# Second attention: stack groups built one by one in the period before, first scores spread over the period, front part one batch further ahead

## The chip, the core and the metric

The kernel runs on one core of a Trainium2 chip. The metric is the device time of one execution in microseconds (us). The core has five engines that run their own instruction queues in order and wait for one another on semaphores: PE (TensorE, matmuls), DVE (VectorE), ACT (ScalarE), POOL (GpSimd) and SP (SyncE, which here only issues DMAs). Matmul results land in PSUM, which has 8 banks of 128 x 512 float32 values; DVE and ACT read them from there.

## What is computed

Two transformer layers in float32 on 16 batches of 256 rows with 128 features: attention, mixture of experts, attention, mixture of experts, each with a residual and a layer norm behind it. The change touches only the second attention:

```python
def _L1_attn_ref(x, w_dk, b_dk, w_dv, b_dv, w_uk, b_uk, w_uv, b_uv, w_o, b_o):
    c_k = x @ w_dk + b_dk
    c_v = x @ w_dv + b_dv
    k = c_k @ w_uk + b_uk
    v = c_v @ w_uv + b_uv
    ...                                  # 16 heads of 8 features
    q = _apply_rope(q, cos, sin)
    k = _apply_rope(k, cos, sin)
    attn = jnp.einsum('bhid,bhjd->bhij', q, k) * scale
    attn = jax.nn.softmax(attn, axis=-1)
    out = jnp.einsum('bhij,bhjd->bhid', attn, v)
    return out @ w_o + b_o
...
x = _layernorm(x + _L1_attn_ref(x, ...), axis=-1)
```

The input x of this attention is itself the layer norm of the first expert layer's output. It is finished here, batch by batch: the two expert rows of a token are loaded, weighed, added and normalised.

## The kernel before

The program runs five stages one after another: `attention0`, `routed0`, `attention1`, `routed1`, `final1`. The change is inside `attention1`, which also does the routing of the second expert layer and, at its end, two shared experts.

**Work of one batch, in three parts.** The *front part* makes the input: POOL's `weigh_rows` (L1724), DVE's `incoming_variances` and `incoming_rows`, PE's transposes `incoming`, ACT's copy, DVE's `incoming_low`; then PE's `latents` and `keys` with their copies on ACT, the rotation of q (`rotate_q_first`, `rotate_q_rest`), `values`, and the rotation of k. The *middle part* packs q and k so that a matmul of 128 rows gets float32 precision out of split operands: `stacks`, in four groups of four heads. For each group PE does four matmuls into a bank and ACT (groups 0 and 2, bank R0) or DVE (groups 1 and 3, bank R1) copies them masked to q_stk and k_stk. Then come the first scores, `first_scores` (PE, L1323, two matmuls a head), whose only use is the row maximum that `maxima` on DVE (L1871) takes of each head. `negate` turns the 16 maxima round, PE transposes them (L1331) and DVE copies them into the tile a_mt (L1883). The *last part* computes the transposed scores of two heads at a time (`scores(t)`, L1338 and L1341, eight times), ACT's exp, and four groups of `outputs`. Behind it a tail divides by the row sums (`tail_heads`), projects (`tail_columns`, `tail_project`), adds the residual, normalises (`tail_rows`, `variances`, `normalise`, `tail_store`) and routes the rows (`router`, `route`, `ranks`, `slots`, POOL's scatters).

**Order.** All queues are written out by hand in a function `batches(i, routed)` for each engine, two batches a call. `batches(0)` and the last call are unrolled and a loop stands between them. In period n the kernel does the last part of batch n, the tail of batch n-1, the routing of batch n-2, the middle part and the rotation of batch n+1, and the front part up to the keys of batch n+2. In one period the stack groups come at t = 2 and 3 and all 16 first scores at t = 4 to 7, alternating between banks R0 and R1. R0 and R1 also serve the tail. PSUM has no bank free: four hold the transposed scores (ST), one the outputs (PV), one everything small (MISC). The time of a period is that between two copies into a_mt, because `scores(0)` waits for it.

## Time and profile before

| | |
|---|---|
| three runs | median 1727.14 us (1725.19 to 1736.2) |
| profiled execution | 1723.3 us, of which its span 1721.3 us |
| PE (matmul) busy | 1440.0 us, 84% |
| DVE busy | 1125.6 us, 65% |
| ACT busy | 868.7 us, 50% |
| POOL busy | 649.2 us, 38% |
| 256 maxima, L1871 | 166.6 us of DVE, 686 ns each |
| 512 matmuls of first scores, L1323 | 125.0 us of PE, 42.4 us idle before them, mostly for a_mx |

Busy time is not work at full speed: matmuls are pipelined and their ends are modelled, so the distance from the start of one to the start of the next is the better measure of its cost. Names are those of tiles: a_mx holds the maxima, a_o the divided outputs, a_nrm the normalised rows, a_qk_h and a_qk_l the rotated q and k in two parts, a_yw the weighed rows. "PEclk" is the granted clock of PE as a share of 2.4 GHz.

### The profile page before, as it was taken

The page shows a single profiled execution, that of the slowest core. Times are in us where ns is not written, and L with a number is a line of the kernel's source. Part 1 is how long each engine was busy: PE and PEld are TensorE (multiplying, and loading weights), DVE is VectorE, ACT ScalarE, POOL GpSimd, SP SyncE. Part 2 cuts the span into 40 slices and gives each one's busy share as a digit, 9 for nine tenths or more (in the row PEclk, how much of TensorE's full clock was granted, in tenths as well). Part 3 has the DMA queues.
Part 4 walks back from the last instruction along what each step waited for, and adds up shares of the span by engine and source line. Part 5 has one row for each costly group of instructions (what it writes and reads, how often), then busy time and mean ns, then how long its engine had stood idle before and what let it go on. Part 6 is the DMA issues. An engine that isn't in the chain of part 4 may idle for free. (4 is left out here: it accounts for less than half of the span.)

```text
span 1721.3 us, 35747 instructions
## 1 busy us (share of the span) xinstructions
PE 1440.0 (84%) x10839; PEld 1161.8 (67%) x10840; DVE 1125.6 (65%) x3482; ACT 868.7 (50%) x2311; POOL 649.2 (38%) x978
## 2 busy tenths in 40 slices
PE   5999999999999992999964788888888889989960
PEld 4777777777777771888853566666666666759950
DVE  4777776777777772666644677777787677473326
ACT  3656665666666660555531345444544454763313
POOL 1344445444444442233321222333234333325652
PEclk9999999999999995999985699899989999999985
DMA  6102020202202000111116011021010300013314
GB/s 207 64 19 69 18 69 22 72 28 72 68 19 69 19 9 23 43 46 46 47 39 245 7 63 64 13 69 49 32 63 19 113 6 12 9 32 86 92 54 142
DMA packets 59985, 96.27 MB, mean 56 GB/s; under 512 B 11140, under 2 KB 49412, under 8 KB 57432
## 3 DMA queue, kind: packets, MB, share of 16 engines
q1 hardware_dynamic: 50632, 76.47, 14.2%
q0 software_dynamic: 8864, 18.43, 3.2%
q8 instruction: 30, 0.49, 0.1%
q10 hardware_dynamic: 432, 0.66, 0.1%
q14 instruction: 27, 0.22, 0.0%
HBM read 75.01 MB, written 61.60 MB: 79 GB/s over the span
## 5 line engine op out<-in xcount | busy, mean ns | idle before, releaser
L1593 ACT ACTIVATE a_prob<-psum 128x1024 f32<-128x1024 f32 x128 | 131.8, 1030 | 206.6 <-PE psum L1341 206.4
L362 POOL TENSOR_TENSOR a_prob<-a_prob,a_rl 128x128 f32<-128x128 f32 (+1 forms) x258 | 125.1, 505 | 255.3 <-DVE a_rl L447 255.0
L250 ACT ACTIVATE a_prob<-psum,a_nmx 128x128 f32<-128x128 f32 (+1 forms) x516 | 212.1, 423 | 12.2 <-DVE a_nmx L442 12.2
L1871 DVE TENSOR_REDUCE a_mx<-psum 128x2 f32<-128x512 f32 x256 | 166.6, 686 | 31.1 <-PE psum L1323 30.4
L276 ACT ACTIVATE a_probt<-psum 128x768 f32<-128x768 f32 x128 | 103.7, 810 | 118.3 <-PE psum L639 118.3
L1323 PE MATMUL psum<-a_k_stk,q_stk 128*128 128x256 f32 x512 | 125.0, 357 | 42.4 <-DVE a_mx L1871 36.0
L1323 PEld LDWEIGHTS psum<-a_k_stk,q_stk 128*128 128x128 f32 x512 | 87.4, 222 | 78.1 <-DVE a_mx L1871 64.0
L441 DVE TENSOR_REDUCE a_nmx<-psum 128x2 f32<-128x256 f32 x130 | 55.1, 424 | 119.1 <-PE psum L592 119.1
L771 POOL DMA_INDIRECT yt<-m_yrow,m_dest x71 | 68.0, 957 | 158.1 <-DVE m_yrow L922 158.1
L1338 PE MATMUL psum<-a_mt,a_pick 128*128 128x512 f32 x256 | 118.4, 462 | 0.5 <-DVE a_mt L1883 0.5
L639 PE MATMUL psum<-ident,a_prob 128*128 128x128 f32 x768 | 106.4, 275 | 14.2 <-DVE a_prob L451 14.0
L1341 PEld LDWEIGHTS psum<-q_stk,a_k_stk 128*128 128x128 f32 x512 | 107.3, 210 | 13.5
L1341 PE MATMUL psum<-q_stk,a_k_stk 128*128 128x256 f32 x512 | 110.5, 300 | 0.0
L250 ACT ACTIVATION_READ_ACCUMULATOR a_prob<-psum,a_nmx 128x1 f32 x516 | 108.5, 210 | 0.0
L96 PE MATMUL psum<-a_xt_h,a_wqk_h 128*128 128x256 f32 x262 | 87.8, 335 | 23.1 <-DVE a_xt_l L426 16.3
L288 ACT ACTIVATE a_ot<-psum,a_bias 128x256 f32<-128x256 f32 x128 | 61.1, 478 | 87.5 <-PE psum L665 87.5
L639 PEld LDWEIGHTS psum<-ident,a_prob 128*128 128x128 f32 x768 | 86.3, 141 | 19.5 <-issue 16.4
L989 POOL DMA_INDIRECT yt<-m_yrow,m_dest x78 | 74.6, 957 | 63.4 <-DVE m_yrow L1075 44.5
L1770 POOL DMA_INDIRECT xs<-a_nrm,a_idx x64 | 64.3, 1005 | 87.0 <-DVE a_idx L1961 72.3
L442 DVE TENSOR_REDUCE a_nmx<-psum 128x2 f32<-128x512 f32 x130 | 88.4, 680 | 0.0
L1865 DVE TENSOR_TENSOR q_stk<-psum,a_in_head 128x1024 fp32r<-128x1024 f32 x32 | 39.2, 1224 | 70.7 <-PE psum L1312 70.7
L356 POOL DMA_INDIRECT xs<-a_nrm,a_idx x64 | 64.7, 1012 | 52.2 <-issue 49.8
(345 smaller groups left out, 4302.4 us busy)
## 6 DMA issues: line engine op xcount, KB each, us to landing
xs<-in_fill SPq DMA_DIRECT2D x144, 264.0 KB, 4.3
a_stage<-in_w SPq DMA_DIRECT2D x16, 384.0 KB, 4.1
m_xrow<-xs SPq DMA_DIRECT2D x39, 132.0 KB, 2.3
m_xrow<-xs SPq DMA_DIRECT2D x71, 66.0 KB, 1.8
a_yin<-yt SPq DMA_DIRECT2D x16, 256.0 KB, 2.8
f_yin<-yt SPq DMA_DIRECT2D x8, 512.0 KB, 4.0
yt<-m_yrow,m_dest POOLq DMA_INDIRECT x149, 2.2
a_xin<-in_x SPq DMA_DIRECT2D x17, 128.0 KB, 2.1
```

Of the source, the lines that this page charges most:

```text
L96: nc.tensor.matmul(out, wh, xh, start=start, stop=False)
L250: last = nc.scalar.activation(prob[:, slot, h, at], S[:, 2 * slot + h, at], ACT.Exp, bias=nmx[:, slot, q, h:h + 1], accum_out=lsum[:, slot ...
L276: nc.scalar.activation(probt[:, hp % 2], PT[:, :, 0:SW], ACT.Copy).then_inc(pt_done, 1)
L362: last = nc.gpsimd.tensor_tensor(prob[:, slot, 0, at], prob[:, slot, 0, at], rl[:, slot, 0, q:q + 1].to_broadcast(prob[:, slot, 0, at].sha ...
L442: nc.vector.reduce_max(nmx[:, slot, 1, :], S[:, 2 * slot:2 * slot + 2, P:SW], AX.X, negate=True).then_inc(nmx_done, 1)
L639: last = nc.tensor.transpose(PT[:, h, t * P:(t + 1) * P], prob[:, hp % 2, h, t * P:(t + 1) * P], g.ident[:])
L989: nc.gpsimd.indirect_dma_start(g.yt, bass.IndirectOffsetOnAxis(ap=dest[:, j % YSLOTS, h:h + 1], axis=0), yrow[:, j % YSLOTS, h, :], None). ...
L1323: last = nc.tensor.matmul((R0, R1)[h % 2][:, q * T:(q + 1) * T], q_stk[:, p, h, q * P:(q + 1) * P], k_stk[:, p, h // HG, :], start=True, s ...
L1338: nc.tensor.matmul(out.rearrange("p (k q) -> p k q", k=QB), pick[:, h:h + 1].to_broadcast([P, P]), mt[:].unsqueeze(1).to_broadcast([P, QB, ...
L1341: last = nc.tensor.matmul(out[:, k * T:(k + 1) * T], k_stk[:, p, h // HG, k * P:(k + 1) * P], q_stk[:, p, h, :], start=False, stop=k == QB ...
L1593: nc.scalar.activation(prob[:, k % 2, 2 * (t % 2):2 * (t % 2) + 2, :], ST[:, 2 * (t % 2):2 * (t % 2) + 2, :], ACT.Exp, scale=SCALE).then_i ...
L1871: nc.vector.reduce_max(mx[:, :, h:h + 1], (R0, R1)[h % 2].rearrange("p (q k) -> p q k", q=QB), AX.X).then_inc(mx_done, 1)
```

## The change

Everything keeps its arithmetic and its instructions; what moves is when they are issued, and into which bank.

- The front part, with both rotations, runs one batch further ahead: period n now starts batch n+3 and rotates batch n+2. Values stay with batch n+1, so the latents of v are double-buffered (`vlat`).
- Stack groups 0, 1 and 2 of batch n+2 are built in period n, at t = 3, 5 and 6, and group 3 at the start of period n+1. All four go through bank R1.
- The 16 first scores of batch n+1 are spread over t = 0 to 7 of period n. Twelve use R0; heads 4, 9, 13 and 15 use R1. a_mt is double-buffered.
- More is done before the first period (batch 1 up to its stack group 2, batch 2 up to its keys), and the last two calls of `batches` are unrolled instead of one.

Tiles and the loads of SP (rows of batch n+4 asked for once those of batch n+2 are weighed):

```diff
-    lat = sb("lat", [P, 2, T])
+    klat, vlat = sb("klat", [P, T]), sb("vlat", [P, 2, T])
-    mt = sb("mt", [P, T], F32R)
+    mt = sb("mt", [P, 2, T], F32R)
+    IN_R1 = (4, 9, 13, 15)
```

```diff
+            for m in (2, 3):
+                sp.wait_ge(yw_done, m - 1)
+                rows_of(m, m % 2)
...
-                        sp.wait_ge(yw_done, n + 1)
-                        rows_of(n + 2, half)
+                    if within(n + 4):
+                        sp.wait_ge(yw_done, n + 3)
+                        rows_of(n + 4, half)
```

PE:

```diff
-            def first_scores(h, p, n):
-
-                if h == 0:
-                    pe.wait_ge(stack_act, n * 2)
-                    pe.wait_ge(stack_dve, n * 2)
-                if h >= 2:
-                    pe.wait_ge(mx_done, n * H1 + (h - 1 - H1))
...
+            def heads(p, n, *wanted):
+
+                for h in wanted:
+                    if h % HG == 0:
+                        pe.wait_ge((stack_act, stack_dve)[h // HG % 2], n * 2 - 1 + h // (2 * HG))
+                    before = [b for b in range(h) if (b in IN_R1) == (h in IN_R1)]
+                    if before:
+                        pe.wait_ge(mx_done, n * H1 - H1 + before[-1] + 1)
+                    first_scores(h, p, R1 if h in IN_R1 else R0)
...
+                    second, turned, fresh = within(n + 1), within(n + 2), within(n + 3)
+                    first = lambda *wanted: heads(1 - p, n + 2, *wanted) if second else None
...
+                            if second:
+                                pe.wait_ge(mx_done, n * H1 + H1)
+                                stack(3, R1)
                             pe.wait_ge(mt_done, n + 1)
...
+                        if t == 2:
                             if routed:
                                 pe.wait_ge(lg_done, n - 1)
-                            tail_columns(n + 1)
+                            tail_columns(n + 1, R1)
                             if routed:
                                 router_rows(n - 1, PV)
+                            first(2)
+                        if t == 3:
+                            first(3)
+                            if routed:
+                                pe.wait_ge(lt_done, n - 1)
+                            outputs(0, p, n)
...
+                            tail_project(columns_of(n - 1), n + 1)
+                            first(4)
+                            if turned:
+                                pe.wait_ge(q_split, n + 3)
+                                pe.wait_ge(k_split, n + 3)
+                                pe.wait_ge(mx_done, n * H1 + H1 + 5)
+                                stack(0, R1)
+                        if t == 4:
                             pe.wait_ge(rt_done, n + 1)
                             tail_rows(n + 1)
+                            first(5)
...
                         if t == 5:
+                            if routed:
+                                pe.wait_ge(rk_done, n - 1)
+                            outputs(1, p, n)
+                            first(6)
+                            if turned:
+                                pe.wait_ge(stack_act, n * 2 + 5)
+                                stack(1, R1)
+                            first(7)
+                        if t == 6:
                             tail_store(1 - p, n + 1)
...
+                            first(8)
+                            if turned:
+                                pe.wait_ge(stack_dve, n * 2 + 5)
+                            first(9, 10)
+                            if turned:
+                                pe.wait_ge(mx_done, n * H1 + H1 + 10)
+                                stack(2, R1)
+                        if t == 7:
+                            outputs(2, p, n)
+                            if fresh:
+                                pe.wait_ge(nt_done, n + 1)
+                                incoming(n + 4)
+                            first(11, 12)
+                            if fresh:
+                                pe.wait_ge(rx_done, n + 4)
+                                latents(columns_of(n + 3), n + 4)
+                            if turned:
+                                pe.wait_ge(stack_act, n * 2 + 6)
+                            first(13, 14, 15)
+                    if fresh:
+                        keys(columns_of(n + 3), n + 4)
                     outputs(NGR - 1, p, n)
-                    if within(n + 1):
+                    if second:
                         maxima(n + 2)
...
-            with pe.Fori(1, B // 2 - 1) as i:
+            with pe.Fori(1, B // 2 - 2) as i:
                 batches(i, True)
+            batches(B // 2 - 2, True)
             batches(B // 2 - 1, True)
```

POOL, where `weigh_rows` and the rotation now stand behind the scatters:

```diff
+                    if within(n + 4):
+                        weigh_rows(n + 4, half, i * 16 + 48)
+                    if routed:
                         pool.wait_ge(scattered, n * SCATTERS - SCATTERS)
+                    if within(n + 3):
+                        pool.wait_ge(rx_done, n + 4)
+                        rotate_x(columns_of(n + 3), n + 4, n + 5)
+                        rotate_k(n + 4)
```

DVE:

```diff
+                    if second:
+                        stacks(3, 1 - p, n + 2)
+                    maximum(0)
+                    if turned:
+                        rotate_q_rest(n + 3)
+                    maximum(1)
+                    if turned:
+                        dve.wait_ge(turn_ps, n + 3)
+                    if second:
                         values(1 - p, n + 2)
+                    if turned:
+                        rotate_k(n + 3)
+                    if fresh:
+                        incoming_variances(n + 4)
                     tail_heads(n + 1)
+                    maximum(2)
                     if routed:
                         route_rows(n - 1, PV)
+                        route(p, n - 1)
+                    maximum(3, 4)
+                    if fresh:
+                        incoming_rows(n + 4)
+                    variances(n + 1)
+                    maximum(5)
...
+                    if turned:
+                        maximum(6)
+                        stacks(1, p, n + 3)
+                        maximum(7)
+                    else:
+                        maximum(6, 7)
+                    normalise(1 - p, n + 1)
+                    maximum(8, 9)
+                    tail_store(columns_of(n - 1), n + 1)
+                    maximum(10, 11)
+                    if fresh:
+                        incoming_low(columns_of(n + 3), n + 4)
+                    maximum(12, 13, 14, 15)
+                    if second:
+                        negate(n + 2)
+                    if fresh:
+                        rotate_q_first(n + 4)
+                    if second:
+                        turned_maxima(1 - p, n + 2)
```

**PE behind tail_heads.** The next rows are from PE's queue, in the looped body, from the wait for a_o on. L1367 are the transposes of a_o (`tail_columns`), L1399 those of the router, L1338 and L1341 scores(2). Before:

```order
L1476 REGISTER_ALU
L1367 MATMUL psum<-ident,a_o 128x128 x2
L1399 MATMUL psum<-ident,a_lgt 128x8 x2
L1440 ISA
L1338 MATMUL psum<-a_mt,a_pick 128x512
L1341 MATMUL psum<-q_stk,a_k_stk 128x256 x2
L1338 MATMUL psum<-a_mt,a_pick 128x512
L1341 MATMUL psum<-q_stk,a_k_stk 128x256 x2
L1373 MATMUL psum<-a_ot,a_wu 128x256
```

The same place after the change, where scores(2) are the first four rows, L1373 is `tail_columns`, L1405 the router's, and L1319 a first score of one head:

```order
L1344 MATMUL psum<-a_mt,a_pick 128x512
L1347 MATMUL psum<-q_stk,a_k_stk 128x256 x2
L1344 MATMUL psum<-a_mt,a_pick 128x512
L1347 MATMUL psum<-q_stk,a_k_stk 128x256 x2
L1373 MATMUL psum<-ident,a_o 128x128 x2
L1405 MATMUL psum<-ident,a_lgt 128x8 x2
L1330 REGISTER_ALU
L1319 MATMUL psum<-a_k_stk,q_stk 128x256 x2
```

scores(2) moved ahead of the wait for a_o, and the first scores of head 2 now stand behind `tail_columns`.

**PE at t = 7.** Before the change the transposes of incoming rows (L1391) and an output group (L1351) stood at t = 6, between first scores (L1323) two heads at a time:

```order
L1323 MATMUL psum<-a_k_stk,q_stk 128x256 x2
L1321 REGISTER_ALU
L1323 MATMUL psum<-a_k_stk,q_stk 128x256 x2
L1389 REGISTER_ALU
L1391 MATMUL psum<-ident,a_rows 128x128 x2
L1346 REGISTER_ALU
L1351 MATMUL psum<-a_prob,a_v 32x256 x8
L1321 REGISTER_ALU
L1323 MATMUL psum<-a_k_stk,q_stk 128x256 x2
L1321 REGISTER_ALU
```

After it, from scores(7) on (L1357 outputs 2, L1397 the incoming rows, L1319 heads 11 and 12):

```order
L1344 MATMUL psum<-a_mt,a_pick 128x512
L1347 MATMUL psum<-q_stk,a_k_stk 128x256 x2
L1344 MATMUL psum<-a_mt,a_pick 128x512
L1347 MATMUL psum<-q_stk,a_k_stk 128x256 x2
L1353 REGISTER_ALU
L1357 MATMUL psum<-a_prob,a_v 32x256 x8
L1395 REGISTER_ALU
L1397 MATMUL psum<-ident,a_rows 128x128 x2
L1330 REGISTER_ALU
L1319 MATMUL psum<-a_k_stk,q_stk 128x256 x2
L1330 REGISTER_ALU
L1319 MATMUL psum<-a_k_stk,q_stk 128x256 x2
```

Head 11 follows scores(7), outputs 2 and the incoming rows in one block.

**DVE at the start of a period.** Before, from the copy into a_mt on: the rest of the rotation of q (a_rq), then the values:

```order
L1843 TENSOR_TENSOR a_rq<-a_xsin,a_xcos 128x256
L86 ISA
L1844 CAST a_qk_h<-a_rq 128x256
L86 REGISTER_ALU
L1845 TENSOR_TENSOR a_qk_l<-a_rq,a_qk_h 128x256
L1857 TENSOR_TENSOR a_v<-psum,a_buv 128x32x8
L1838 TENSOR_TENSOR a_ksin<-psum,a_sin 128x256
```

After: stack group 3, the maximum of head 0, the rotation and the maximum of head 1 (the values are the next row):

```order
L1955 TENSOR_TENSOR q_stk<-psum,a_in_head 128x1024
L1957 CAST a_k_stk<-psum 128x256
L1960 ISA
L1961 TENSOR_REDUCE a_mx<-psum 128x2
L1930 REGISTER_ALU
L1931 TENSOR_TENSOR a_rq<-a_xsin,a_xcos 128x256
L86 ISA
L1932 CAST a_qk_h<-a_rq 128x256
L86 REGISTER_ALU
L1933 TENSOR_TENSOR a_qk_l<-a_rq,a_qk_h 128x256
L1960 REGISTER_ALU
L1961 TENSOR_REDUCE a_mx<-psum 128x2
```

Two maxima and a stack group now stand ahead of the values and of everything behind them.

## Rows read from the trace of the kernel before

**Rows 1.** Windows, one period and its slow stretch: us, busy by engine, PEclk

```profile
1197.00:1230.00 33.00, 27.82 (x205) 21.45 (x205) 24.61 (x71) 16.13 (x30) 11.12 (x19) 0.95 0.26 82
1216.00:1219.00 3.00, 3.00 (x11) 2.73 (x12) 2.69 (x7) 0.48 (x1) 0.61 (x1) 0.50 0.00 0
```

**Rows 2.** Waits, 1000 to 1400 us: us in total, times, longest

```profile
PE psum L1323 <- DVE a_mx L1871: 28.8, 17, 2.4
PE psum L1367 <- DVE a_o L1892: 23.6, 12, 2.4
...
DVE q_stk L1865 <- PE psum L1312: 53.6, 24, 4.0
DVE a_mx L1871 <- PE psum L1323: 22.0, 35, 0.8
```

**Rows 3.** Tile a_mt: one copy a batch, ns min/median/max, first and last start

```profile
L1883 DVE CAST a_mt<-psum x16: 411/412/413, 964.3 to 1463.9; 32x256 fp32r<-32x256 f32 x16
```

**Rows 4.** DVE timeline, three of these copies: start, us, instruction, idle before

```profile
1027.06 0.41 DVE L1883 CAST a_mt<-psum 32x256 fp32r<-32x256 f32 x1 [0.39 <-PE psum L1331]
...
1401.60 0.41 DVE L1883 CAST a_mt<-psum 32x256 fp32r<-32x256 f32 x1 [0.15 <-PE psum L1331]
...
1434.85 0.41 DVE L1883 CAST a_mt<-psum 32x256 fp32r<-32x256 f32 x1 [0.23 <-PE psum L1331]
```

**Rows 5.** PE timeline, second half of one period

```profile
1220.63 0.39 PE L1338 MATMUL psum<-a_mt,a_pick 128*128 128x512 f32 x1
...
1221.56 1.09 PE L1323 MATMUL psum<-a_k_stk,q_stk 128*128 128x256 f32 x4
1222.55 0.43 PE L1391 MATMUL psum<-ident,a_rows 128*128 128x128 f32 x2
1222.91 1.07 PE L1351 MATMUL psum<-a_prob,a_v 128*32 128x256 f32 x16
1223.91 0.74 PE L1323 MATMUL psum<-a_k_stk,q_stk 128*128 128x256 f32 x4
1224.48 0.40 PE L1338 MATMUL psum<-a_mt,a_pick 128*128 128x512 f32 x1
...
1229.39 0.40 PE L1331 MATMUL psum<-ident,a_mh 128*32 128x128 f32 x2
```

**Rows 6.** DVE timeline of the same period

```profile
1199.35 0.41 DVE L1857 TENSOR_TENSOR a_v<-psum,a_buv 128x256 f32<-128x256 f32 x1
...
1201.77 0.49 DVE L1892 TENSOR_TENSOR a_o<-psum,a_rs 128x128 f32<-128x128 f32 x2
...
1208.90 1.23 DVE L1865 TENSOR_TENSOR q_stk<-psum,a_in_head 128x1024 fp32r<-128x1024 f32 x1 [1.53 <-PE psum L1312]
...
1210.38 0.17 DVE L1943 MAX8 a_top<-a_lt 128x8 f32<-128x8 f32 x1
...
1211.55 0.49 DVE L1917 BATCH_NORM_STATS2 a_cstats<-a_res 128x6 f32<-128x128 f32 x2
...
1213.35 2.57 DVE L1871 TENSOR_REDUCE a_mx<-psum 128x2 f32<-128x512 f32 x4
...
1224.45 0.69 DVE L1871 TENSOR_REDUCE a_mx<-psum 128x2 f32<-128x512 f32 x1 [0.84 <-PE psum L1323]
...
1229.82 0.41 DVE L1883 CAST a_mt<-psum 32x256 fp32r<-32x256 f32 x1 [0.39 <-PE psum L1331]
```

**Rows 7.** Tile a_qk_h, DVE: the same cast on q (a_rq) and on k (a_rk)

```profile
L1844 DVE CAST a_qk_h<-a_rq x16: 294/1014/1019, 927.2 to 1435.9; 128x256 fp32r<-128x256 f32 x16
...
L1844 DVE CAST a_qk_h<-a_rk x16: 293/294/294, 930.2 to 1437.9; 128x256 fp32r<-128x256 f32 x16
```

**Rows 8.** POOL timeline, start of the same period

```profile
1197.12 1.22 POOL L1728 TENSOR_TENSOR a_yw<-a_yin,a_pr 128x512 f32<-128x512 f32 x1
```

**Rows 9.** PE, then DVE, timeline ahead of the first period

```profile
938.00 1.20 PE L1323 MATMUL psum<-a_k_stk,q_stk 128*128 128x256 f32 x4 [1.74 <-DVE a_k_stk L1867]
...
952.86 4.33 DVE L1927 TENSOR_SCALAR a_rows<-a_res,a_cmv,a_crstd 128x128 f32<-128x128 f32 x2 [0.82 <-POOL a_crstd L1740]
```

321 lines of the change are left out of this document (167 added, 154 removed).

## Prediction

> **What bounds the kernel now.** I read the windows first, then the waits of one engine, then timelines of one batch period, because the change touches only the second attention, a stage of 16 batches between about 905 and 1500 us. "Period" is the time from one copy into a_mt to the next, since the scores of a batch cannot start before its copy. The 16 copies start at 964.3 to 1463.9 us [rows 3], 33.3 us apart on average. In one 33 us period the vector engine (DVE) is busy 24.61 and TensorE (PE) 27.82, a figure that counts overlaps of pipelined matmuls; added up by start-to-start distances PE's work is about 24.2 us [rows 1]. So no engine is full: the period is a chain handed back and forth. The waits show its links [rows 2]: PE waits for maxima (2.4 us, once a period) and for a_o (2.4), DVE waits 53.6/24 = 2.2 us for each stack group and up to 0.8 for a first score. ACT and POOL have slack.
>
> Durations at the full clock are start-to-start. PE: scores of two heads 0.93, transposes of incoming rows 0.36, one output group 1.0, two unstalled first scores 0.57, so 0.28 each [rows 5]; a stack group of four matmuls is taken as 0.47. DVE: a maximum 0.63 in a row of four, and it starts 0.54 after its first matmul [rows 5, 6]; one stack group 1.5; route 1.17; the two variance groups behind it 1.8, so 0.9 each; from the values to the end of a_o 2.9 [rows 6]. The end of the period is transposes, 0.43 to the copy, 0.41 copy [rows 5, 6]. These are used in a walk through the new order, time 0 being the end of the copy.
>
> **First half of the new period.** DVE builds stack group 3 (to 1.5), maximum 0 (2.3), the rest of the q rotation, maximum 1 after PE's first(1) (4.3), values, k rotation, then the variances of the batch ahead and tail_heads. The cast to a_qk_h takes 1014 ns on q and 294 on k [rows 7]; on q it runs beside weigh_rows on POOL [rows 8]. The two neighbours of that cast are stretched likewise, 2.8 us against 1.15 in all. In the new order POOL waits for the variances at this point, so I take 1.15, a gain of 1.6. The Trainium skill (SBUF — State Buffer, "Who interferes with whom") says that a DVE instruction with two SBUF inputs and a POOL instruction that reads SBUF block one another, the second to issue waiting out the first; it would still bite wherever weigh_rows lands now, which is weighed below. The rest: 4.3 + 2.9 + 0.9 for the variances = a_o done at 8.1, later than today's 5.4, although the contention is gone. PE, whose scores(2) end at 6.6, waits 1.6 for it.
>
> Behind a_o, PE must do tail_columns, router_rows and only then first(2), while DVE's next item is maximum 2: 0.14 + 0.34 + 0.22 + 0.54 = 1.24 of idle DVE, to 9.3. Route ends at 11.35, maximum 3 at 12.0. first(4) stands behind outputs 0 and the projection, so maximum 4 ends at 13.3 (0.6 idle), and PE's stack(0) waits 1.0 for it. tail_rows follow stack(0) and scores(4), so the variances start at 15.15 (1.0 idle) and maximum 5 ends at 16.7. PE waits 0.6 for slots, does outputs 1, then first(6): maximum 6 starts at 18.6 (1.3 idle).
>
> **Second half.** Maximum 6, stack group 1, maximum 7 and normalise end at 22.1; PE has waited 1.6 for nrm with first(8) and first(9) queued behind that wait. Maxima 8 and 9 end at 24.2, after 0.85 idle; stack(2) waits for maximum 9. Then PE does stack(2), scores(7), outputs 2 and incoming, 0.47 + 0.95 + 1.0 + 0.36, before first(11). DVE has finished maximum 10 at 25.1 and sits until 27.6: 2.5 us, the largest stall. Heads 11 and 12 share one bank, so PE's first(12) waits for maximum 11 (28.3). Latents, first(13) to first(15) and their maxima end at 32.2. PE finishes keys and outputs 3 at 33.1, transposes, and the copy ends at 33.95.
>
> DVE's idle adds up to 9.4 us against today's 33 - 24.6 = 8.4, which eats most of the 1.6 that its work falls by. The old stalls, 2.2 at each stack group and 2.4 before the third maximum, are gone, but single-bank hand-overs and PE blocks standing ahead of a first score take their place. So the walk gives 33.95 against 33.25 for an undisturbed period today (1401.60 to 1434.85 [rows 4]): no gain. I trust it to 1 us either way. Outer bounds of the period: 29.3 if half of the 9.4 idle proves unnecessary, 36 if a half-clock stretch falls on the chain (below).
>
> Periods 0 and 1 carry no routing: without route, slots and ranks the walk gives 32.8 each. Period 13 loses the incoming front part (31.6) and period 14 all rotation and stacks too (27.0). Today these cost 62.8 together, 33.25 and 29.05 [rows 3, 4]. Periods 2 to 12 cost 1401.60 - 1027.06 = 374.5, or 34.05 each, 0.8 above the undisturbed one. That surplus comes from stretches in which PE's granted clock is 0.50, 1.2 GHz instead of 2.4 [rows 1].
>
> **What is added ahead of the first period.** Today first scores start at 938.0 and the first copy ends at 964.7 [rows 3, 9]. PE works there at half clock. New order: the rows of batch 1 come first, variances 0.9, power 0.7, rows 1.3, transposes 0.7, so first scores start 3.6 later. Latents and keys of batch 1 are cut in between maxima, 1.3 and 1.5 of PE plus hand-overs to ACT and DVE: the maxima end at 959.5, where today they end at 951.2. Negation, both rotations and the copy bring 963.4. Then, still before scores(0), stack groups 0 to 2 of batch 1 go one after another through bank R1 (three times 0.9 of PE, 2.0 of ACT, 1.6 of DVE, to 969.9) and the whole front part of batch 2 follows: variances, power, rows, transposes, latents, keys and xsin with ACT between, 9.2 us, to 979.1. Against that, the 4.33 us that incoming_rows cost beside POOL's casts [rows 9] are no longer there; the figures above already take 1.3 for it. Sum: 979.1 - 964.7 = +14.4. Bounds are +9 if the front part overlaps the stacks better and +18 if the casts on POOL still stretch the rows. No wait on memory is added: the rows of each batch are asked for two periods ahead, as are the weights.
>
> **Sum.** 14.4 before the loop; periods 0 and 1: 2 x 32.8 - 62.8 = +2.8; periods 2 to 12: 11 x 33.95 - 374.5 = -1.1; the same clock surplus kept, 11 x 0.8 = +8.8, because PE's waits are shorter but more, and its work is now on the chain; periods 13 and 14: -1.7 - 2.1 = -3.8. Together +21.1 on the profiled execution's own 1723.3: 1744.4. The median of the runs stands 3.8 above that execution, so 1748. About 1% (17 us) is what a measurement of this kernel can tell from no change.
>
> **Rivals.**
> *The pipeline works* (0.13). What speaks for it: DVE needs only 24 us a period, and stack groups, 2.2 us of waiting each, are now asked for early. With P for the period, all terms together are 15 P - 496.9, so it turns faster than today below P = 33.1, and by 1% below 32.0. That needs 2 us of the walk's idle to be wrong, above all the 2.5 before maximum 11. At P = 31 the change is -32, time 1695. Against: each of these stalls is fixed by the order of instructions on PE.
> *Full clock* (0.20). The longest PE wait falls from 2.4 to 1.6, so no slow stretch appears: 1748 - 8.8 = 1739.
> *The clock falls every period* (0.15). Between 20.6 and 24.3 PE works only about 1.2 of 3.7 us, much as today ahead of the slow stretch. A slow stretch then covers scores(7), outputs 2 and incoming, right on the chain: 2.3 us of work costs nearly twice, +1.95 in each of 15 periods instead of the surplus: 1748 - 9 + 29 = 1768. The Trainium skill (TensorE: Matmul & The Clock Gate, "A second HAM failure mode: psum-queue depth-cycling") describes just this: many small idles between matmul groups make the clock swing between its two levels; by that rule this case is the likelier one.
> *POOL collides with the negation* (0.07). weigh_rows now runs behind keep_rows and the scatters, and with rotate_x fills POOL from about 27.8 to 33.4, where DVE negates the maxima from SBUF at 32.2. One POOL instruction of up to 1.2 [rows 8] could hold it, 0.4 of which PE's outputs 3 hide: +0.8 in 15 periods, 1760. It is the State Buffer page's rule from above that would do this.
> *The walk with the surplus* (0.45), my forecast, own range 1738 to 1758.
>
> Faster by over 1%: 0.13. Slower by over 1% (above 1744.4): two thirds of the forecast's cases, 0.29, plus 0.15 and 0.07, 0.51. Within: 0.36. The range leaves out the first rival and takes in the last three: 1724 to 1771, its low end a period 0.6 us under the full-clock walk with 5 less ahead of it.
>
> **What would show it.** Right: first copy's end near 979; copies 33.5 to 35 apart in the loop; a DVE wait of 2 to 2.5 before one maximum a period, for PE L1319, just ahead of incoming_low; the q cast at 294 ns; PE waiting 1.6 for a_o and for nrm. Wrong: copies under 32 apart with DVE waits on first scores under 4 us a period, or a first copy before 974. A slow clock stretch at the end of each period instead of its middle would show the third rival.

## The result, and the profile of the changed kernel

| | before | changed |
|---|---|---|
| median | 1730.74 us (1724.12 to 1739.41) | 1745.25 us (1738.88 to 1749.07) |
| ratio | | 1.0076, 95% interval 1.005 to 1.0103 |
| profiled execution, of which its span | 1723.3, 1721.3 | 1739.2, 1737.3 |
| DVE, PE busy | 1125.6, 1440.0 us | 1097.2, 1419.6 us |
| periods 2 to 12 together | 374.5 us | 375.5 us |

Slower by 0.76%: within the 1% that the forecast counted as no change, though the interval of the ratio excludes 1. The forecast was 1748.

The copies into a_mt are the markers of the periods. In the DVE timeline of the changed kernel (start, us, instruction, idle before it and what ended it) they answer to [rows 4]; two come from the prologue and the first periods:

```profile
960.73 0.41 DVE L1972 CAST a_mt<-psum 32x256 fp32r<-32x256 f32 x1
...
976.99 1.22 DVE L1955 TENSOR_TENSOR q_stk<-psum,a_in_head 128x1024 fp32r<-128x1024 f32 x1
...
1009.01 0.41 DVE L1972 CAST a_mt<-psum 32x256 fp32r<-32x256 f32 x1 [0.40 <-PE psum L1337]
...
1213.28 0.41 DVE L1972 CAST a_mt<-psum 32x256 fp32r<-32x256 f32 x1 [0.40 <-PE psum L1337]
...
1248.05 0.41 DVE L1972 CAST a_mt<-psum 32x256 fp32r<-32x256 f32 x1 [0.40 <-PE psum L1337]
```

The first copy no longer starts the loop: three stack groups and a whole front part stand behind it, and stack group 3, the first work of period 0, starts at 976.99. Behind it, in us from copy to copy, come 33.79 (period 1), then 33.90, 34.80, 33.96, 33.88, 33.94, 34.77, 33.95, 33.86, 33.94, 34.78, 33.72 (2 to 12), 33.25 and 27.44. Periods 2 to 12 do the same work and are called the looped periods here, although in the changed kernel the last of them is already unrolled. Eight of these eleven take 33.7 to 34.0, as walked; the other three have a slow clock stretch.

The period that starts at 1213.28, same view:

```profile
1221.17 0.49 DVE L1981 TENSOR_TENSOR a_o<-psum,a_rs 128x128 f32<-128x128 f32 x2
1222.90 0.69 DVE L1961 TENSOR_REDUCE a_mx<-psum 128x2 f32<-128x512 f32 x1 [1.24 <-PE psum L1319]
...
1226.28 0.69 DVE L1961 TENSOR_REDUCE a_mx<-psum 128x2 f32<-128x512 f32 x1 [0.71 <-PE psum L1319]
...
1228.95 0.50 DVE L1989 BATCH_NORM_STATS2 a_stats<-psum 128x6 f32<-128x128 f32 x2 [1.47 <-PE psum L1385]
...
1232.30 0.69 DVE L1961 TENSOR_REDUCE a_mx<-psum 128x2 f32<-128x512 f32 x1 [1.11 <-PE psum L1319]
...
1236.46 1.29 DVE L1961 TENSOR_REDUCE a_mx<-psum 128x2 f32<-128x512 f32 x2 [0.77 <-PE psum L1319]
...
1242.35 0.69 DVE L1961 TENSOR_REDUCE a_mx<-psum 128x2 f32<-128x512 f32 x1 [3.62 <-PE psum L1319]
```

The seven rows are the end of a_o and the stalls that the walk named, before maximum 2, maximum 4, the variances, maxima 6, 8 and 11. This period is one of the three with a slow stretch; in the other eight the last wait is 2.44 to 2.46 instead of 3.62. The waits of PE and DVE from 1040 to 1440 us (total, times, longest) answer to [rows 2]:

```profile
DVE a_mx L1961 <- PE psum L1319: 86.5, 85, 3.6
PE psum L1319 <- DVE a_mx L1961: 25.1, 46, 0.9
DVE a_stats L1989 <- PE psum L1385: 18.4, 12, 2.1
PE psum L1391 <- DVE a_nrm L1999: 15.1, 12, 1.3
PE psum L1373 <- DVE a_o L1981: 14.4, 12, 1.4
```

DVE's 53.6 us for stack groups are gone, but its wait for first scores grew from 22.0 in 35 pieces to 86.5 in 85. PE's longest wait fell from 2.4 to 1.4. Tile a_qk_h, as in [rows 7], now shows the cast on q at the speed of the one on k:

```profile
L1932 DVE CAST a_qk_h<-a_rq x16: 293/294/295, 926.5 to 1421.3; 128x256 fp32r<-128x256 f32 x16
...
L1932 DVE CAST a_qk_h<-a_rk x16: 293/294/297, 929.5 to 1424.2; 128x256 fp32r<-128x256 f32 x16
```

And three windows (us, busy by engine with instructions, PEclk, DMA): a stretch of the loop, and inside it the slow stretch of the same period.

```profile
1040.00:1440.00 400.00, 316.57 (x2411) 242.22 (x2412) 276.91 (x837) 191.09 (x350) 129.74 (x215) 0.99 0.14 47
```

```profile
1237.80:1240.60 2.80, 2.80 (x11) 2.44 (x10) 0.93 (x2) 1.53 (x5) 1.94 (x3) 0.51 0.15 48
```

Before, the window 1000 to 1400 us:

```profile
1000.00:1400.00 400.00, 337.26 (x2414) 261.67 (x2418) 299.03 (x827) 191.47 (x357) 134.40 (x214) 0.92 0.16 52
```

The mean granted clock in the loop rose from 0.92 to 0.99.

### The profile page after: what moved, and what is told of

It reads as the page before. It is cut to its first block and busy times, and to the rows that moved or that the text cites. A ratio compares the mean times of both kernels' runs of the same rounds, so it can differ in the third digit from the quotient of the medians.

```text
span 1737.3 us, 35622 instructions
## 1 busy us (share of the span) xinstructions
PE 1419.6 (82%) x10839; PEld 1141.2 (66%) x10840; DVE 1097.2 (63%) x3482; ACT 871.4 (50%) x2311; POOL 645.7 (37%) x978
## 5 line engine op out<-in xcount | busy, mean ns | idle before, releaser
L1961 DVE TENSOR_REDUCE a_mx<-psum 128x2 f32<-128x512 f32 x256 | 173.0, 689 | 121.3 <-PE psum L1319 120.9
L1319 PE MATMUL psum<-a_k_stk,q_stk 128*128 128x256 f32 x512 | 116.7, 323 | 36.1 <-DVE a_mx L1961 35.9
L1319 PEld LDWEIGHTS psum<-a_k_stk,q_stk 128*128 128x128 f32 x512 | 78.9, 198 | 58.8 <-DVE a_mx L1961 44.9
L1344 PE MATMUL psum<-a_mt,a_pick 128*128 128x512 f32 x256 | 109.3, 427 | 0.8 <-DVE a_mt L1972 0.5
L1347 PEld LDWEIGHTS psum<-q_stk,a_k_stk 128*128 128x128 f32 x512 | 99.5, 194 | 12.0
L1347 PE MATMUL psum<-q_stk,a_k_stk 128*128 128x256 f32 x512 | 104.6, 287 | 0.0
L1658 ACT ACTIVATE q_stk<-psum,a_in_head 128x256 fp32r<-128x256 f32 x128 | 50.1, 475 | 70.4 <-PE psum L1313 70.4
L356 POOL DMA_INDIRECT xs<-a_nrm,a_idx x64 | 64.7, 1011 | 52.4 <-issue 49.9
L661 PE MATMUL psum<-a_probt,a_v 128*64 128x256 f32 x512 | 84.0, 407 | 0.0
```

The source lines that it names most:

```text
L661: nc.tensor.matmul(out[:, 0:T], v[:, hp % 4, 0, at], probt[:, hp % 2, h, 0:T], start=True, stop=False)
L1319: last = nc.tensor.matmul(bank[:, q * T:(q + 1) * T], q_stk[:, p, h, q * P:(q + 1) * P], k_stk[:, p, h // HG, :], start=True, stop=True)
L1344: nc.tensor.matmul(out.rearrange("p (k q) -> p k q", k=QB), pick[:, h:h + 1].to_broadcast([P, P]), mt[:, p].unsqueeze(1).to_broadcast([P, ...
L1347: last = nc.tensor.matmul(out[:, k * T:(k + 1) * T], k_stk[:, p, h // HG, k * P:(k + 1) * P], q_stk[:, p, h, :], start=False, stop=k == QB ...
L1961: nc.vector.reduce_max(mx[:, :, h:h + 1], bank.rearrange("p (q k) -> p q k", q=QB), AX.X).then_inc(mx_done, 1)
```

## The experiments

Each kernel ran beside the kernel before on the same chip, with 4 to 10 executions of the kernel under test, and each ratio is to that one. "Slow" counts, of the eleven looped periods, those with a stretch at half clock, read from windows of 0.5 us. "Period" is the distance of two copies into a_mt in a looped period without such a stretch, or, in brackets, where there is none, with one only; in the kernels built on the one before it is that of a period with an odd number, for a reason that is given below. "Mean" is the mean of the eleven. The last three columns come from one profiled execution each.

| kernel | built on | median | ratio (95%) | slow | period | mean |
|---|---|---|---|---|---|---|
| before | | 1726.42 to 1731.85 | 1 | 11 | (33.25) | 34.05 |
| changed | | 1745.25 | 1.0076 | 3 | 33.9 | 34.14 |
| e1_head11 | changed | 1739.87 | 1.0081 (1.0042 to 1.012) | 2 | 33.9 | 34.14 |
| e2_head2 | changed | 1747.02 | 1.0083 (1.0051 to 1.0116) | 5 | 33.85 | 34.38 |
| e3_weigh_back | changed | 1738.99 | 1.0077 (1.0043 to 1.011) | 3 | 33.9 | 34.15 |
| e8_var_late | changed | 1740.52 | 1.0068 (1.0041 to 1.0096) | 11 | (34.15) | 34.20 |
| e9_in_early | changed | 1744.6 | 1.008 (1.0052 to 1.0108) | 3 | 33.9 | 34.28 |
| e10_both | changed | 1740.92 | 1.0079 (1.0055 to 1.0102) | 9 | 33.1 | 33.93 |
| e11_in_first | changed | 1735.25 | 1.0023 (0.9989 to 1.0057) | 10 | 33.3 | 34.04 |
| e12_in_first_var | changed | 1720.78 | 0.9927 (0.9894 to 0.9959) | 4 | 32.5 | 32.93 |
| e4_weigh_late | before | 1717.28 | 0.9936 (0.9914 to 0.9959) | 11 | (33.3) | 34.06 |
| e5_fill | before | 1700.8 | 0.9845 (0.98 to 0.9889) | 4 | 31.07 | 32.05 |
| e6_split_wait | before | 1706.86 | 0.9851 (0.9819 to 0.9884) | 11 | (31.85) | 32.65 |
| e7_fill_wait | before | 1673.3 | 0.9662 (0.9632 to 0.9691) | 2 | 29.77 | 30.34 |

### Where does the 1.6 us of the q cast go? e3, e4, e6

**e3_weigh_back** puts `weigh_rows` of the changed kernel back to the start of POOL's period (and the rows of batch 3 out of the prologue):

```diff
+                        weigh_rows(n + 3, 1 - half, (i + half) * 16 + 32)
...
-                    if within(n + 4):
-                        weigh_rows(n + 4, half, i * 16 + 48)
```

> The changed kernel with POOL's weigh_rows put back to the start of the period, beside the rotation of q on DVE (the rows asked for and weighed are the same). Theory (the two contend and the chain to a_o sets the first half): the q cast goes from 294 to about 1000 ns, a_o ends 1.6 us later, and so does the period: 33.9 to about 35.3, +20 us in all. Rival (the first half has slack): the cast gets longer and the period stays within 0.4 us.

The time did not move: ratio 1.0077, period 33.9. That is the number of the rival, but the cast did not get longer, so neither case was tested. In one period POOL's timeline, and DVE's, show why:

```profile
1210.10 1.04 POOL L1805 TENSOR_TENSOR a_yw<-a_yin,a_pr 128x512 f32<-128x512 f32 x1
1211.22 0.74 POOL L1810 TENSOR_TENSOR a_ysum<-a_yw 128x256 f32<-128x256 f32 x1
```

```profile
1210.67 1.23 DVE L1953 TENSOR_TENSOR q_stk<-psum,a_in_head 128x1024 fp32r<-128x1024 f32 x1
...
1213.19 0.29 DVE L1930 CAST a_qk_h<-a_rq 128x256 fp32r<-128x256 f32 x1
```

In those two us DVE now copies stack group 3 out of PSUM, unstretched, and the cast comes after POOL's two instructions have ended. The expectation took the start of POOL's period for what matters; it is the overlap with the cast.

**e4_weigh_late** does the converse on the kernel before: `weigh_rows` behind the scatters, one batch further ahead.

```diff
-                    if within(n + 2):
-                        weigh_rows(n + 2, half, i * 16 + 32)
...
+                    if within(n + 3):
+                        weigh_rows(n + 3, 1 - half, (i + half) * 16 + 32)
```

> The kernel before with only POOL's weigh_rows moved behind the scatters, one period ahead, and the loads of rows one batch earlier. Theory (the change's one true gain is the contention it removes): the q cast falls to 294 ns, a_o ends 1.5 us earlier, the period goes from 33.25 to about 31.8, about -20 us in all. Rival: stack groups and exps set the first half, and the period stays within 0.4 us of 33.25.

The cast took 294 ns, but the gain was half of the 20 us expected, 11 by the medians, and none of it lies in the looped periods: 34.06 on average against 34.05. Periods 0 and 1, without routing, took 30.24 and 29.19 instead of 31.92 and 30.88, but they also lost a slow stretch each, so that the 1.7 is not the cast's alone. In the others POOL reached its product of x and cosine late, and DVE's rotation waited for it (waits, 1000 to 1400 us) and then ran its first product beside it in 0.94 us instead of 0.40:

```profile
DVE a_rq L1849 <- POOL a_xcos L1715: 7.7, 10, 0.9
```

**e6_split_wait** leaves `weigh_rows` in place and makes POOL wait until the rotation has been split, which is all that it needs:

```diff
+                    if within(n + 1):
+                        pool.wait_ge(k_split, n + 2)
                     if within(n + 2):
                         weigh_rows(n + 2, half, i * 16 + 32)
```

> The kernel before with one wait added: POOL starts weigh_rows only when the rotation of k is done (k_split), so that it no longer runs beside the rotation of q, and still ahead of rotate_x of the next batch. Theory (contention on the chain to a_o, 1.6 us): q cast 294 ns, PE waits about 0.6 instead of 2.3 us for a_o, period 33.25 to about 31.8, -20 us in all. Rival (weighing late as in the run before this one gained nothing in the loop because the first half does not set the period): 0 to -5.

The expectation was met: 22 us by the medians of that comparison, and periods of 31.84 and 31.95 (5 and 3) instead of 33.25, each with one slow stretch; on average the looped periods are 1.4 shorter too. PE's wait for a_o shrank as expected, against 23.6, 12, 2.4 in [rows 2]:

```profile
PE psum L1367 <- DVE a_o L1894: 8.8, 13, 1.2
```

So the contention was worth 1.4 us a period on the path, and one added wait buys it. The changed kernel got rid of it too. That its looped periods still take 34.14 on average, against 32.65, says what the new order costs beside a kernel without that contention: 1.5 us a period.

### What do the waits for stack groups cost? e5, e7

**e5_fill** fills DVE's wait for the first stack group of the kernel before with route and the variances of the incoming rows:

```diff
                         route_rows(n - 1, PV)
+                        route(p, n - 1)
+                    if within(n + 2):
+                        incoming_variances(n + 3)
                     if within(n + 1):
                         stacks(1, 1 - p, n + 2)
                         stacks(3, 1 - p, n + 2)
```

(the same lines are taken out behind the stacks.)

> The kernel before with only DVE's order changed: route and the incoming variances stand ahead of stack groups 1 and 3 instead of behind them, in the 2.6 us in which DVE waits for PE. Theory (the waits for stack groups can be filled without building them a period sooner): maximum 0 starts about 1.9 us earlier, the period is about 31.4, about -26 us in all. Rival (the first scores then wait for PE's outputs 1 and for exps): under -8 us.

27 us by the medians, 26 were expected. DVE's wait for stack groups fell from 53.6, 24, 4.0 to

```profile
DVE q_stk L1865 <- PE psum L1312: 34.5, 26, 2.2
```

This is the stall that the change goes after with double buffers, a deeper pipeline and a rewritten order; a few moved lines of DVE take the part of it that was on the path. The 2.2 us a period are not the stall alone: the slow stretch that every period of before has, 16 to 23 us behind the copy, is gone too. No run parts the two, but in e7, where periods 9 and 10 have a stretch at that place, they take only 0.3 more than the like periods without one. Four periods of e5 have a stretch at another place, 7 to 12 us behind the copy; there it costs 1.5 (33.54 against 32.02 and 32.65 against 31.07). **e7_fill_wait** has both edits.

> Both on the kernel before: route and incoming variances ahead of the stack groups on DVE, and the wait on POOL. Theory: the gains are on one chain and add up, period 31.07 to about 29.6, -45 to -48 us against the kernel before, about 1680. Rival: once route fills the wait for a stack group, an earlier a_o only lengthens that wait, and the pair gives what the first alone gives, about 1700.

The two add up, and more: 0.9845 times 0.9851 is 0.970, and 0.9662 was measured, 56 us less than before where 45 to 48 were expected. It is the best version, and by the two ratios 4% under the changed kernel. Its undisturbed periods take 29.76 to 30.00 when their number is odd, but 30.83 to 30.94 in periods 4, 6, 8 and 12.

**The longer even periods** are not the clock's doing, and they stand in the kernel before as well: period 10 takes 34.17, its neighbours 33.24, all with one slow stretch at about the same place. Their ends differ most, in the negation of the maxima on DVE (first and third instruction; period 9, then period 10), with POOL's rotation of the next batch beside it in period 10:

```profile
1297.04 0.18 DVE L1876 TENSOR_SCALAR a_mh<-a_mx 128x32 fp32r<-128x32 f32 x1
1297.34 0.19 DVE L1878 TENSOR_TENSOR a_mh<-a_nmx,a_mh 128x32 fp32r<-128x32 f32 x1
...
1330.78 0.76 DVE L1876 TENSOR_SCALAR a_mh<-a_mx 128x32 fp32r<-128x32 f32 x1
...
1331.65 0.69 DVE L1878 TENSOR_TENSOR a_mh<-a_nmx,a_mh 128x32 fp32r<-128x32 f32 x1
```

```profile
1330.77 0.73 POOL L1709 TENSOR_TENSOR a_x<-xth,xtl 128x256 f32 x1 [1.52 <-DMA xs<-a_nrm,a_idx]
1331.58 0.72 POOL L1712 TENSOR_TENSOR a_xcos<-a_x,a_cos 128x256 f32<-128x256 f32 x1
```

In period 9 POOL starts on these two only at 1297.53, when the negation is over. So the kernel before has a second contention, of 0.9 to 1.1 us in a period that it hits; e7 keeps it. In the changed kernel these instructions take 0.17 to 0.19 in every period. No run removes this contention alone.

### What holds the period of the changed kernel? e1, e2, e9, e11

**e1_head11** attacks the largest stall: head 11 goes to PE ahead of outputs 2, head 12 ahead of the incoming rows.

```diff
+                            first(11)
                             outputs(2, p, n)
+                            first(12)
                             if fresh:
                                 pe.wait_ge(nt_done, n + 1)
                                 incoming(n + 4)
-                            first(11, 12)
```

> The changed kernel with one thing moved: PE issues first scores of head 11 straight after scores(7), ahead of outputs 2, and head 12 ahead of the incoming transposes. Theory (the order of PE fixes the stalls): the DVE wait of 2.5 us before maximum 11 falls to about 1, the undisturbed period from 33.9 to about 32.6, the whole by about 15 x 1.2 = 18 us, to about the time of the kernel before. Rival (PE's own work behind it, latents, keys and outputs 3, ends the period): the wait falls but the period stays at 33.9 and the time moves by under 4 us.

The rival had the number right, not the reason. DVE's wait before maximum 11 fell from 2.44 to 1.1, but it then stood 1.6 before the next `incoming_low` (xtl), and the period stayed 33.9. PE waited for the same tile, where no wait was expected:

```profile
PE psum L96 <- DVE xtl L2023: 13.7, 11, 1.3
```

**e2_head2** was the control, head 2 ahead of `tail_columns` and behind the wait for a_o.

```diff
+                            pe.wait_ge(o_done, n + 1)
+                            first(2)
                             ...
                             tail_columns(n + 1, R1)
                             if routed:
                                 router_rows(n - 1, PV)
-                            first(2)
```

> The changed kernel with first(2) put ahead of tail_columns on PE, behind the wait for a_o. Theory (a wait counts only if nothing later hides it): the DVE wait before maximum 2 falls from 1.24 to about 0.7 us, but maximum 4 still waits for PE's first(4), so the period stays at 33.9 within 0.2. Rival (every stall of DVE adds to the period): -0.5 us a period, -8 in all.

As expected, nothing: period 33.85. The wait before maximum 2 fell to 0.67, and that before maximum 4 grew from 0.71 to 1.22.

**e9_in_early** takes e1 and puts the incoming rows ahead of outputs 2 as well.

```diff
                             first(11)
+                            if fresh:
+                                pe.wait_ge(nt_done, n + 1)
+                                incoming(n + 4)
                             outputs(2, p, n)
                             first(12)
```

> The changed kernel with PE's last block in the order: first score of head 11, incoming transposes, outputs 2, head 12, latents. Head 11 alone ahead of outputs 2 gained nothing: DVE's wait before its maximum went, but PE then waited 1.3 us for xtl, because the incoming transposes came later. Theory (the end of the period is one chain over both, and both have to be early): PE's wait for xtl falls under 0.3 us, DVE's wait before maximum 11 stays under 1.2, the undisturbed period falls from 33.9 to about 32.9, 12 to 15 us in all, to a ratio near 1.000. Rival (the wait moves on to the maxima of heads 12 and 13, which share banks with what stands ahead of them): the wait for xtl goes but the period stays above 33.5, at most 5 us.

Missed again. PE now did the incoming transposes 1.3 us sooner in its block and still waited 1.3 us for xtl; period 33.9. Neither PE's nor DVE's queue shows the reason. ACT's does (timeline, in the period that starts at 1218.73):

```profile
1244.04 1.57 ACT L1659 ACTIVATE q_stk<-psum,a_in_head 128x256 fp32r<-128x256 f32 x4 [1.88 <-PE psum L1313]
1245.48 0.40 ACT L1660 ACTIVATE a_k_stk<-psum 128x256 fp32r<-128x256 f32 x1
1245.74 1.05 ACT L1665 ACTIVATE a_prob<-psum 128x1024 f32<-128x1024 f32 x1
1246.64 0.42 ACT L1670 ACTIVATE a_osb<-psum 128x256 f32<-128x256 f32 x1
1246.91 0.43 ACT L1686 ACTIVATE xth<-psum 128x256 f32 x1
```

PE's transposes had run from 1245.00 to 1245.38. The copy that DVE and then PE wait for stands in ACT's queue behind 2.0 us of stack copies for group 2, an exp and an output copy, and starts 1.5 us after its input is there. ACT is 48% busy, and for these 1.5 us it is what the chain waits for. Periods 13 and 14 agree: they have no incoming rows, so this copy is missing, and there e1's edit did gain, 32.04 instead of 33.25 (a slow stretch in both) and 26.67 instead of 27.44.

**e11_in_first** moves that copy ahead of the stack copies, with PE's transposes right behind stack(2), DVE's `incoming_low` ahead of maximum 11, and PE's latents ahead of outputs 2.

```diff
                                 stack(2, R1)
+                            if fresh:
+                                pe.wait_ge(nt_done, n + 1)
+                                incoming(n + 4)
                         if t == 7:
+                            first(11)
                             ...
+                                latents(columns_of(n + 3), n + 4)
                             outputs(2, p, n)
+                            first(12)
```

```diff
                             tail_store(columns_of(n - 1), n + 1)
+                            if within(n + 3):
+                                incoming(columns_of(n + 3), n + 4)
                             if within(n + 2):
                                 stacks(2, p, R1, n + 3)
```

> The changed kernel with the front part of the batch ahead pulled out of the last block on three engines: PE does the incoming transposes right behind stack group 2, ACT copies them before its 2.0 us of stack copies instead of behind these, exp(7) and an output copy, DVE does incoming_low before maximum 11, and PE does head 11 and the latents before outputs 2. Theory (the end of the period was held by ACT's queue: stack copies 2.0, exp 1.0, output copy 0.4, and only then the incoming rows, for which DVE and PE waited 1.6 and 1.3 us): PE's wait for xtl goes, its block from scores(7) to the transposes of the maxima runs nearly without waits, the period falls from 33.9 to about 32.3, 20 to 25 us in all, ratio about 0.994. Rival (the wait only moves, as it did twice: to the copies of the latents or of group 2's stack for head 13): the period stays above 33.3, under 8 us. If the granted clock falls under 0.96 over 1040 to 1440 us, that part of the gain is lost to it.

PE's wait for xtl is gone; DVE still waits 1.4 for xth, off the path as far as the period shows. Where like is set beside like, the gain is there, though smaller than expected: period 2, without a slow stretch in either kernel, takes 33.30 instead of 33.90, and period 1 takes 31.58 instead of the 32.54 of e9. (Periods 13 and 14 show nothing new: 32.20 and 26.70, as in e1.) The edit moves work on three engines at once, so the 0.6 is not shown to be the ACT copy's alone. But periods 3 to 12 take 34.05 to 34.16, and each of them has a slow stretch. In one of them (windows of the 14 us before it, and of it):

```profile
1220.00:1234.00 14.00, 10.85 (x88) 8.10 (x86) 9.52 (x35) 7.35 (x13) 2.54 (x8) 1.00 0.00 0
1234.80:1237.80 3.00, 3.00 (x13) 2.80 (x13) 1.30 (x3) 1.21 (x4) 2.08 (x4) 0.50 0.14 45
```

Three of the 3.4 us at the lower clock, over stack(2), the incoming rows and scores(7): the third rival of the forecast, which the changed kernel shows in 3 looped periods of 11 and this one in 10.

### What does the clock do to a gain? e8, e10, e12

**e8_var_late** brings the end of a_o forward in the changed kernel: `incoming_variances` go behind route, and POOL counts before its power.

```diff
-                    if fresh:
-                        incoming_variances(n + 4)
                     tail_heads(n + 1)
                     maximum(2)
                     if routed:
                         route_rows(n - 1, PV)
                         route(p, n - 1)
+                    if fresh:
+                        incoming_variances(n + 4)
```

> The changed kernel with the incoming variances behind route instead of ahead of tail_heads on DVE (and POOL's power behind its counts to match). Theory (the variances placed there delay a_o and all behind it): a_o 0.9 us earlier, maximum 4 then waits for PE only, period 33.9 to about 33.2, -10 us in all. Rival: PE's tail block hides it, period unchanged.

PE's wait for a_o fell from 1.4 at most to 0.5, and the looped periods take 34.0 to 34.4. Each has a slow stretch, in this one from 1238.5 on:

```profile
1225.00:1238.00 13.00, 9.66 (x80) 7.18 (x79) 9.24 (x34) 7.01 (x13) 3.33 (x9) 1.00 0.00 0
1238.50:1241.50 3.00, 2.92 (x12) 2.44 (x10) 1.11 (x3) 1.50 (x5) 2.18 (x3) 0.50 0.13 45
```

**e10_both** is e9 with the edit of e8, **e12_in_first_var** is e11 with it.

> The same, and the variances of the batch ahead behind route as well (alone they made a_o 0.7 us earlier a period and gave nothing, and PE's granted clock was 0.50 for about 3 us in every period, over scores 7 and outputs 2). Theory (two independent delays, of which the clock had eaten the first): if the clock keeps at 0.99 over the periods, 0.7 us a period less than the other kernel of this call, ratio near 0.993, period 32.2. Rival (the idle time of PE ahead of stack(2) sets the clock, whatever stands behind it): the granted clock again 0.95 over 1040 to 1440 us, a stretch at 0.50 in every period, and the period no shorter than that of the other kernel, ratio 1.000 or above.

> The same, with the variances of the batch ahead behind route as well. Theory: now 0.7 us a period less than the other kernel of this call, ratio about 0.988. Rival (the clock): as in both earlier kernels with this edit the granted clock falls to 0.50 in every period for about 3 us, 0.95 to 0.96 over 1040 to 1440 us, and the period is no shorter than the other kernel's.

e10 behaved as its rival said in nine looped periods, about 34.1 each. But two have no slow stretch, and they take 33.12 and 33.11, against 33.9 of e9: the edit is worth 0.8 a period, and a slow stretch, which costs 1.0, hid it. For e12 the rival was wrong. Seven of its looped periods have no slow stretch, five of these take 32.45 to 32.6 (the other two, 2 and 11, 32.82 and 33.10), and it is 11 us faster than before by the medians (1040 to 1440 us):

```profile
1040.00:1440.00 400.00, 329.91 (x2493) 252.75 (x2491) 287.32 (x852) 194.44 (x361) 133.23 (x219) 0.98 0.14 47
```

33.9 less 0.6 (e11's one clean looped period) less 0.8 (e10) is 32.5: the two delays were independent. Why the clock stays up in seven periods of e12, in one of e11 and in none of e8 was not found; a stretch costs more than either edit gives. The counts are from one profile each, but the mean clock of the whole kernel, in every execution, bears them out: 0.936 to 0.941 in the changed kernel, 0.929 to 0.934 in e8, 0.930 to 0.936 in e10 and e11, 0.938 to 0.942 in e12.

## Why the prediction was right, and where it was not

The median came out within 3 us of the forecast, and most of the steps behind it are borne out, but the nearness is in part luck. The change itself was forecast at 21.1 and measured at 14.5 by the medians and 15.9 by the profiled executions. Slower by over 1% was given 0.51 and did not come; within 1% was given 0.36 and did. By terms, on the profiled executions:

| term | predicted | measured |
|---|---|---|
| ahead of period 0 | +14.4 | 976.9 - 964.7 = +12.2 |
| periods 0 and 1 | +2.8 | 32.5 + 33.8 - 62.8 = +3.5 |
| periods 2 to 12 undisturbed | -1.1 | 11 x 33.9 - 374.5 = -1.6 |
| clock surplus in them | +8.8 | 375.5 - 372.9 = +2.6 |
| period 13 | -1.7 | 33.25 - 33.25 = 0 |
| period 14 | -2.1 | 27.44 - 29.05 = -1.6 |
| sum | +21.1 | +15.1 |

The first measured figure is the end of the front part, 976.9, just ahead of stack group 3, against the end of the copy before. The last copy into a_mt starts 15.1 later, the span is 16.0 longer. The median of the runs stands 6.1 above the profiled execution, where 3.8 was added; that gave 2.3 back by chance. Two slips of the working bore on nothing that came: "a first copy before 974" was named as a sign of being wrong, and the first copy did start at 960.73, but the working itself puts that copy's end at 963.4 and means the start of scores(0), 979.1. And 15 P - 496.9 leaves out the clock surplus of 8.8; with it the pipeline pays below P = 32.5, not 33.1.

**The walk.** Predicted 33.95, measured 33.9. Copy to the end of a_o: 8.1 against 8.0. Idle before maximum 2: 1.24 and 1.24. Maximum 4, 0.6 and 0.71; variances, 1.0 and 1.47; maximum 6, 1.3 and 1.11; maximum 8, 0.85 and 0.77; maximum 11, 2.5 and, where the clock holds, 2.44. PE's wait for a_o and for nrm, 1.6 each, came out at 1.2 and 1.3. The q cast fell to 294 ns. Thus the stalls named, at single-bank hand-overs and behind blocks of PE, stand where the walk put them, row by row.

**What the walk did not say.** It called the 2.5 us before maximum 11 the largest stall, and the first rival hung on it "above all". e1 took most of it away and gained nothing in the looped periods: a stall's size was read as its worth. The path at that place ran through ACT (stack copies, exp, output copy, then xth), an engine that the forecast had dismissed with "ACT and POOL have slack". The walk counted ACT's copies as latencies and never as a queue. The size of the period came out right all the same, because the two chains take nearly equal times: xtl starts 28.5 us behind the copy in the changed kernel, where head 11 is late, and 28.8 in e1 and e9, where ACT's copy is. That the chain walked was as long as the one left out is luck.

**The clock surplus** was the term most off. The working kept all 0.8 us a period, "because PE's waits are shorter but more", and took all of it for the clock's. It also took 33.25 for an undisturbed period, though [rows 1] has a stretch at 0.50 inside just such a period. In the kernel before, every looped period has at least one stretch, and four, which have more (4, 5, 8 and 12), make up 7.8 of the 8.8. Period 12, with a second stretch 6 to 10 us behind the copy, takes 35.53, 1.4 more than period 10. But period 10 itself is 0.9 above its neighbours through the negation that POOL stretches, and periods 4 and 12 have that too, 6 and 8 in part. By an estimate from these rows about 3.5 of the 8.8 is this contention, and the clock's share about 5. The changed kernel loses both: three of eleven periods have a stretch, at 0.9 each, so 2.6 in place of 8.8, and the negation is never stretched. Period 1 has a stretch as well, which is why it misses its walked 32.8 (e3, without one there, takes 32.50); period 13 has one too, but that accounts for only part of its 1.65 over the walked 31.6. So the truth lay between the full-clock rival and the forecast. The third rival's mechanism is real, at the place it named, between 23 and 28 us behind the copy, and at half its price, 0.9 to 1.0 where 1.95 was worked out. The Trainium skill (TensorE: Matmul & The Clock Gate, "A second HAM failure mode: psum-queue depth-cycling") has many small idles between matmul groups make the clock swing; the traces agree as far as it swings once in some periods, behind the idle time ahead of stack(2), and no run separates the number of idles from their length.

**POOL and the negation** did not meet in the changed kernel: the three negating instructions took 0.17 to 0.19 each in every period. The rival feared for the new order what the old one already had, POOL's rotation beside the negation in periods 4, 10 and 12. The price of contention on the q cast, taken as 1.6, was 1.4 on the path by e6. The Trainium skill (SBUF — State Buffer, "Who interferes with whom") has a DVE instruction with two SBUF inputs and a POOL instruction that reads SBUF block each other. e3 agrees as far as it goes, since its DVE instruction with PSUM and one SBUF tile as inputs was not stretched in the same two us. But the cast, stretched to 1014 ns, and the first negating instruction, stretched to 0.76 us, have one SBUF input each, so that rule does not account for them; the runs show them stretched and not why.

**Ahead of the loop** 14.4 was 2.1 too much. The first of the first maxima starts 2.7 later than before, not 3.6. The new order would have to earn these 12 us back, 0.8 in each of 15 periods, and earns none.

## What to carry to other kernels

When a period is a chain over engines with slack, the largest stall is seldom the one to buy: ask what is late next if it goes, and look in the queue of each engine that the next link passes, the idle ones too. Price the cheapest repair of each stall before a deeper pipeline: here one wait on POOL and a few moved lines on DVE gave 3.4%, while the pipeline, costlier ahead of the loop, gave nothing. And read the granted clock by period before calling an edit worthless: an edit that seemed to give nothing was worth 0.8 us a period wherever the clock held. Set periods of the same number of stretches beside each other, and look for a pattern of even and odd periods before the clock is blamed.

## What was not expected of the hardware

A mean granted clock of 0.99 instead of 0.92 brought little, because what a slow stretch of 3.4 us costs depends on its place: 0.3 us in e7 16 to 21 us behind the copy, where most of those of before lie, 0.8 to 1.3 at 23 to 28 us in the changed kernel and those built on it, and 1.5 in e5 at 7 to 12 us. And getting better lowered the clock: with either edit that takes idle time off the path (e8, e11) a stretch at 0.50, 3.0 to 3.5 us long, came into nearly every looped period, where the changed kernel has it in 3 of 11; with both it fell back to 4. Beside POOL a DVE cast of 128x256 lasted about 710 or 1014 ns instead of 294; it went whenever the two did not overlap, in whichever of three ways they were kept apart (e4, e6 and, but for one cast of 709 ns, e3). The same contention stretched two small DVE instructions of 128x32 from 0.18 to 0.7 us in some periods, and those were 0.9 to 1.1 us longer.
